# The adds and the first product of the norm blocks on VectorE instead of GpSimd and ScalarE

### What is the reference?

```python
x = L0_attn_x
xn = _layernorm(x, axis=-1)                 # norm block of layer 0
s = _L0_attn_ref(xn, ...)
g = _silu(_L0_ffn_ref(xn, ...))
x = x + s * g
xn = _layernorm(x, axis=-1)                 # norm block of layer 1
s = _L1_attn_ref(xn, ...)
g = _silu(_L1_ffn_ref(xn, ...))             # one expert for each token
x = x + s * g
xn = _layernorm(x, axis=-1)                 # norm block of layer 2
s = _L2_attn_ref(xn, ...)
g = _silu(_L2_ffn_ref(xn, ...))             # two experts, weighted by a softmax
x = x + s * g
xn = _layernorm(x, axis=-1)                 # norm block of layer 3
...
```

### Which lines change?

The adds of `s` to `x` go from GpSimd to VectorE, and the first product of `top == 2` goes from ScalarE to VectorE. VectorE's order within the loop over batches is new: the statistics of batch b now stand behind its add in the same step, where they stood one step later, and the second half of batch b + 1 stands between the two.

```diff
-        if combine:
-            @block.gpsimd
-            def _(pool):
-                for b in range(NB):
-                    pool.wait_ge(scaled, b + 1)
-                    nc.gpsimd.tensor_tensor(tiles(k.x, b), tiles(k.x, b), tiles(k.s, b), ALU.add).then_inc(added, 1)
-
         @block.scalar
         def _(act):
-            def first_half(b):
-                act.wait_ge(k.got[b], arrived[b])
-                for t in range(TPS):
-                    tile = b * TPS + t
-                    ins = nc.scalar.activation(k.g[:, tile, :], rows[:, b % RING, t, 0, :], ACT.Identity,
-                                               scale=k.share[:, 0, tile:tile + 1])
-                ins.then_inc(half_sum, 1)
-
-            if top == 2:
-                first_half(0)
             for b in range(NB):
-                if top == 2 and b + 1 < NB:
-                    first_half(b + 1)
...
         @block.vector
         def _(dve):
+            def first_half(b):
+                dve.wait_ge(k.got[b], arrived[b])
+                for t in range(TPS):
+                    tile = b * TPS + t
+                    ins = nc.vector.tensor_scalar(k.g[:, tile, :], rows[:, b % RING, t, 0, :], k.share[:, 0, tile:tile + 1],
+                                                  None, ALU.mult)
+                ins.then_inc(half_sum, 1)
+
             def second_half(b):
-                dve.wait_ge(k.got[b], arrived[b])
                 dve.wait_ge(half_sum, b + 1)
...
+            def add(b):
+                dve.wait_ge(scaled, b + 1)
+                nc.vector.tensor_tensor(tiles(k.x, b), tiles(k.x, b), tiles(k.s, b), ALU.add).then_inc(added, 1)
...
             if top == 2:
+                first_half(0)
                 second_half(0)
             for b in range(NB):
                 if top == 2 and b + 1 < NB:
-                    second_half(b + 1)
+                    first_half(b + 1)
                 if combine:
                     scale(b)
-                    if b >= 1:
-                        measure(b - 1)
-                    if b >= 2:
-                        collect(b - 2)
-                else:
-                    measure(b)
-                    if b >= 1:
-                        collect(b - 1)
-            if combine:
-                measure(NB - 1)
-                collect(NB - 2)
+                if b >= 1:
+                    collect(b - 1)
+                if combine:
+                    add(b)
+                if top == 2 and b + 1 < NB:
+                    second_half(b + 1)
+                measure(b)
             collect(NB - 1)
```

### What does the profiler show before the change?

One profiled execution on the slowest core, in us unless ns is written; L12 is line 12 of the kernel. 1 busy time (PEld: TensorE's weight loads), 2 busy tenths in 40 slices (PEclk: granted clock), 3 DMA queues, 4 the chain that ended last, 5 costly groups with the idle time before them and its releaser, 6 DMA issues. The chain is left out here.

```text
span 2507.1 us, 41619 instructions
## 1 busy us (share of the span) xinstructions
PE 2039.7 (81%) x14039; PEld 1319.7 (53%) x14039; DVE 1469.9 (59%) x4072; ACT 1171.9 (47%) x2377; POOL 467.1 (19%) x546
## 2 busy tenths in 40 slices
PE   3435998459537999999999999999796288899976
PEld 3324995438434555555555555555595144444445
DVE  4675223542356767776777777777464666667434
ACT  1123553234312666666666666666232215555542
POOL 0163550154410111111110000000064300000000
PEclk9867998669758999999999999999898558889888
DMA  3413662046323000000000000001275223223001
GB/s 126 131 42 107 229 212 74 1 143 231 118 68 85 10 10 10 10 10 10 10 8 1 1 1 1 1 1 52 65 256 175 92 74 108 64 75 109 6 10 34
DMA packets 120664, 173.63 MB, mean 69 GB/s; under 512 B 16184, under 2 KB 79776, under 8 KB 120016
## 3 DMA queue, kind: packets, MB, share of 16 engines
q1 hardware_dynamic: 108448, 141.97, 17.9%
q0 software_dynamic: 11584, 23.91, 2.8%
q10 hardware_dynamic: 432, 5.19, 0.5%
HBM read 68.27 MB, written 45.40 MB: 45 GB/s over the span
## 5 line engine op out<-in xcount | busy, mean ns | idle before, releaser
L1901 ACT ACTIVATE t_p<-t_p,t_low 128x512 f32<-128x512 f32 x512 | 369.4, 722 | 333.6 <-DVE t_low L1972 333.5
L1972 DVE CUSTOM_DVE_ANT_0 t_p<-bank,L_skewed 128x512 f32<-128x512 f32 x512 | 332.6, 687 | 276.7 <-PE bank L1794 276.7
L129 PE MATMUL pair<-ident,t_p 128*128 128x128 f32 x2048 | 279.9, 280 | 0.0
L129 PEld LDWEIGHTS pair<-ident,t_p 128*128 128x128 f32 x2048 | 219.0, 141 | 94.8 <-issue 92.5
L2314 ACT ACTIVATE alibi_p<-pair 128x1024 f32<-128x1024 f32 (+1 forms) x192 | 168.8, 883 | 162.7 <-PE pair L2201 162.5
L2051 POOL COPY t_wide<-t_inverse 128x512 f32<-128x512 f32 x64 | 39.1, 611 | 914.1 <-DVE t_inverse L1988 905.2
L2373 DVE CUSTOM_DVE_ANT_0 alibi_junk<-bank,alibi_later 128x512 bf16<-128x512 f32 (+1 forms) x256 | 150.9, 623 | 93.1 <-PE bank L2213 90.7
L2213 PE MATMUL bank<-alibi_k_aug,alibi_q_aug 32*128 32x512 f32 (+1 forms) x256 | 104.9, 554 | 36.2 <-DMA alibi_k_aug<-aug_k 16.2
L1794 PEld LDWEIGHTS bank<-t_k_hi,t_q_hi 64*128 64x128 f32 x512 | 47.7, 183 | 161.6 <-issue 149.6
L1794 PE MATMUL bank<-t_k_hi,t_q_hi 64*128 64x512 f32 x512 | 127.8, 496 | 3.5 <-DVE t_low L1972 3.2
L1816 PE MATMUL pair<-t_pT,t_v 128*64 128x512 f32 x512 | 123.8, 605 | 1.5 <-DVE t_hT L1995 1.5
(11 more groups left out here) (489 smaller groups left out, 4380.7 us busy)
## 6 DMA issues: line engine op xcount, KB each, us to landing
L0moe_w<-L_packed SPq DMA_DIRECT2D x39, 578.0 KB, 3.4
L2moe_w<-L_skewed SPq DMA_DIRECT2D x39, 450.0 KB, 3.1
L1moe_w<-L_packed SPq DMA_DIRECT2D x23, 578.0 KB, 3.4
alibi_q_aug<-aug_q SPq DMA_DIRECT2D x8, 1024.0 KB, 7.5
alibi_k_aug<-aug_k SPq DMA_DIRECT2D x8, 1024.0 KB, 7.8
L_skewed<-bias_table SPq DMA_DIRECT2D x16, 448.0 KB, 9.1
slots<-g ACTq DMA_DIRECT2D x3, 1690.0 KB, 11.2
L0moe_xs<-slots SPq DMA_DIRECT2D x39, 130.0 KB, 3.3
```

What stands on the lines that cost most here:

```text
L129: last = nc.tensor.transpose(out[0:piece.shape[1], j * P:j * P + piece.shape[0]], piece, ident[0:piece.shape[0], 0:piece.shape[0]])
L1901: nc.scalar.activation(p[:, u % RING, :], p[:, u % RING, :], ACT.Exp, bias=low[:, u % 16:u % 16 + 1], scale=-1.0, accum_out=sums[:, n % 2, ...
L1972: nc.vector.tensor_tensor_reduce(out=p[:, u % RING, :], in0=score_ps[h][:], in1=skewed[:, (n % PAIRS) * 2 + h, start:start + SEQ], scale=- ...
```

### How long did it take before?

| | |
|---|---|
| median of three runs | 2508.88 us (2508.2 to 2531.01) |
| profiled execution | 2508.88 us |
| its span | 2507.1 us |
| mean granted TensorE clock | 0.888 |
| PE busy | 2039.7 us, 81% |
| DVE busy | 1469.9 us, 59% |
| ACT busy | 1171.9 us, 47% |
| POOL busy | 467.1 us, 19% |

### What happened to the run time?

New time over old: 1.0065, so slower.

| | before | after |
|---|---|---|
| median of 18 runs | 2521.03 us (2508.2 to 2535.48) | 2535.19 us (2523.0 to 2550.53) |
| ratio, with its 95% interval | | 1.0065 (1.0042 to 1.0088) |
| the profiled execution's span | 2507.1 us | 2531.9 us |
| mean granted TensorE clock of it | 0.888 | 0.879 |
| DVE busy | 1469.9 us | 1488.8 us |

The kernel became slower, by 0.65%. By the interval that is 16.4 us (10.6 to 22.2) of 2521 us. The two profiled executions differ by 24.8 us, more than the ratio says, so the first thing is to see which part of the 24.8 us belongs to the change.

The account below looks back on a forecast made before the run. The prediction took VectorE to set the pace in the three norm blocks that combine the layers. It summed 2508.9 + 10.9 (layer 3) + 3.2 (layer 1) + 3.2 (layer 2) = 2526 us, 0.7% slower, range 2514 to 2536 us.

Parts of the forecast that it names:

- the time that it started from: Whole kernel before the change: taken as 2508.9 us, to which the added times of the blocks were summed.
- the size of layer 3's added work: Last norm block: eight adds at 0.68 us and eight first halves at 1.04 us, 13.8 us more on VectorE.
- layer 0's block at nothing: Norm block of layer 0: only the order of aggregate and statistics is exchanged, so no time is added.
- The mechanism: Three combining norm blocks: VectorE sets the pace and pays added operations in full; relieving ScalarE and GpSimd frees nothing.
- The prediction's own sum of growth: The three combining norm blocks: 10.9 + 3.2 + 3.2 us on top of 2508.9 us.
- layer 3's block grows by 10.9 us: Last norm block: 13.8 us of added VectorE work, less 1.4 us and about 1.5 us, leaves +10.9 us.
- 1.4 us of earlier start: Last norm block: VectorE starts at 1939.49 instead of 1940.87 us, taken off the added work.
- 1.5 us had been taken off: Last norm block: about 1.5 us saved without GpSimd beside VectorE, as in the 2.06 us combination where 1.14 is the rule.
- layer 1's block grows by 3.2 us: Layer 1: eight adds give 5.4 us, waits of 1.3 us and 0.9 us on products go; layer 2 taken the same.
- waits for its own results could add 9.6 us: VectorE, product to add to statistics: 48 waits of 0.2 us give 2536 us; slower by over 1% had chance 0.14.
- The difference in collisions: GpSimd's presence beside VectorE: if it costs several times what was taken off, the kernel ends near 2512 us.

### Why was the prediction right or wrong?

The main cause: in the norm blocks of layers 1, 2 and 3 VectorE was already the engine that set the end, and it was given the adds of GpSimd and the first product of ScalarE. The three blocks grew by 3.51, 3.36 and 7.51 us, 14.4 us; layer 0's block grew by 1.1 us by the new order alone. That is 15.5 us, and the measured ratio of 1.0065 (1.0042 to 1.0088) stands for 16.4 us. With only the adds moved the three blocks grew by 10.3 us, and with only the first product moved, away from GpSimd's adds, layer 3's grew by 5.4 us. With dead VectorE operations put into the kernel before, which made the blocks 15.0 and 29.2 us longer, the time grew by ratios of 1.0087 (1.0057 to 1.0117) and 1.0119 (1.0081 to 1.0158): within the intervals, a longer block costs its own length.

Two steps of the prediction failed: the time that it started from, which was 12 us too low, and the size of layer 3's added work. A smaller term, layer 0's block at nothing, was missed as well. The mechanism was right.

- The predicted 2526 us; the measured median is 2535.2 us. The failed step is the base, "2508.9 + ...". It was the median of three runs, one of which had taken 2531 us; over 18 runs the kernel before has a median of 2521.0 us. Above that median 2526 us would be a growth of 5 us, and the medians differ by 14.2 us. The prediction's own sum of growth was 17.3 us. The time lies within the range of 2514 to 2536 us only by 0.8 us, which is luck: the base was 12 us too low and the sum 3 us too high.
- That VectorE sets the pace in these blocks, and that ScalarE and GpSimd gain nothing by being relieved: right. That the time grows by 0.7%, where the ratio was 1.0065, is closer than the terms deserve, as layer 3's was 3.4 us too large and others were too small or left out.
- That layer 3's block grows by 10.9 us: wrong in size, it grew by 7.5 us. The mis-sized term is "8 x (0.68 + 1.04) = 13.8 us more". For the add it took a duration where start to start counts, and for the first product the normalization, which reads two scalars where the product reads one: 1.04 us for four. Measured, four first products take 0.87 us of which 0.78 us count, and the add 0.58 us of its 0.67: 8 x 1.36 = 10.9 us. From that go 1.4 us of earlier start, as said, 1.7 us for operations no longer held beside GpSimd's adds, where 1.5 us had been taken off, and about 0.3 us as the balance of small waits: 7.5 us. The rows to see it were there in the kernel before, the held ones too (start us, us, engine line, operation):

```profile
1947.43 1.49 DVE L371 SCALAR_TENSOR_TENSOR g<-L3norm_rows,share,g 128x128 f32<-128x128 f32 x4
...
1950.50 1.21 DVE L371 SCALAR_TENSOR_TENSOR g<-L3norm_rows,share,g 128x128 f32<-128x128 f32 x4
...
1952.24 0.86 DVE L385 BATCH_NORM_STATS2 L3norm_stat<-x 128x6 f32<-128x128 f32 x4
...
1961.69 0.82 DVE L377 TENSOR_TENSOR s<-s,L3norm_gate 128x512 f32<-128x512 f32 x1
```

  The product with the gate that starts at 1951.64 us lasts 0.68 us and is followed at 1952.24 us, 0.60 us after its start. The second half (line 371) takes 1.14 us where it is alone; beside an add it took 2.06, then 1.49 and then four times 1.21 or 1.22 us, and the last product 0.82 us.

- That layer 1's block grows by 3.2 us and layer 2's, unread, by as much: 3.51 and 3.36 us. The terms were right in kind: eight adds come, the waits for GpSimd of 1.3 us go, and the product with the gate falls from 796 to 678 ns. Two sizes offset each other: by starts the adds are 8 x 0.58 = 4.6 us and not 5.4, and the wait from an add to the statistics behind it, 0.12 us a batch or about 1.0 us, had no term.
- That the norm block of layer 0 gives nothing: it grew by 1.1 us. Each aggregate now waits for the statistics straight ahead of it, and a batch takes 1.17 instead of 1.04 us. With the order of before put back it took 8.86 us again from the first statistics to the inverse root, as in the kernel before, instead of 9.94 us.
- That waits for its own results could add 9.6 us by 0.2 us each: they cost about a third of that. With the order of before put back and all the work left on VectorE, the three blocks were still 12.1 us above before: 2.3 us went there and 1.1 us in layer 0.

The difference in collisions was seen rightly as small, but it was more than a nuisance. With the first product alone moved and the second half left beside GpSimd's add, the second half took 2.05 instead of 1.14 us, and layer 3's block 9.1 us more than before; with the second half moved clear of the add, 5.4 us more. The four two-input instructions gained 0.91 us beside an add of 1.22 us, one of them lasting 1261 ns where 340 is the median; where the statistics stood beside the add instead, they kept their 0.86 us. The Trainium skill, SBUF — State Buffer, section "Who interferes with whom", says that a VectorE instruction with two SBUF inputs contends with a GpSimd instruction that reads SBUF, and that one with at most one SBUF input outside the 2-port modes does not. The trace agrees on both. Taking GpSimd's adds away thus gives VectorE a little back; it pays for 1.7 of the 10.9 us in layer 3.

What stays open: the ratio's interval, 10.6 to 22.2 us, is too wide to say whether anything beyond the 15.5 us in the four blocks belongs to the change. The fastest of the 18 runs of each kernel, 2508.2 and 2523.0 us, are 14.8 us apart. The 9.2 us that its profile shows behind the last block go with a granted clock of 0.80 instead of 0.82. With the adds alone moved the same stretch took 540.28 us, as before, and with the first product alone 565.30 us at 0.76, so it is not a consequence of the longer blocks that repeats.

### What carries over to other kernels?

Before work is moved from one engine to another, read which of them has no idle time in that very stretch: here VectorE's share over the whole kernel was 59%, but in the norm blocks it was the pace, and two engines with time to spare were relieved at its cost. Cost an added operation by the distance between starts of such operations in the trace, not by its duration, and take a row of the same form for it. Where the order changes, look in every block that shares the code for an operation that now stands straight behind the one it waits for: here that cost 0.12 us each time. Put operations that GpSimd's adds were seen to hold beside something else. And take the base and the expected spread from all runs: where single runs of one kernel span 27 us, three of them do not fix the time to 10 us.

### What did the runs show of the hardware?

- GpSimd's add of 128x512 holds VectorE for most of its length and is hardly held itself. Where the second half of layer 3's combination (four scalar_tensor_tensor of 128x128) overlapped it fully, VectorE lost 0.91 us and GpSimd took 1.22 instead of 1.18 us. In the one case where the first product (four tensor_scalar of 128x128) met it whole, VectorE lost 0.92 us and GpSimd took 1.34 us.
- The first product, a single tensor and a pointer scalar from SBUF, is held too: 1.79 instead of 0.87 us for four. The statistics are not: 0.86 us beside the add. The Trainium skill, SBUF — State Buffer, section "Who interferes with whom", names `tensor_scalar` among the operations that can enter a 2-port mode, where their operands allow it, and then contend with GpSimd. The 1.79 us agree; which mode it ran in is not shown.
- VectorE starts an operation of 128x512 0.60 us after the one ahead (0.68 us long) where it does not need its result, and 0.72 us after it where it does: ten dead operations, each waiting for the one before, took 7.23 us.
- TensorE did nothing in the norm blocks of layers 1, 2 and 3, and its granted clock there was 0.50, which is 1.2 GHz, in every kernel. Behind the last block the same 4848 matmuls took between 442.7 and 468.7 us of busy time in different executions, at granted clocks between 0.82 and 0.76.
